# Two of fifteen PSUM evacuations moved from ScalarE to VectorE in a software-pipelined graph recurrence

## What was changed

The evacuations of x = 10 and x = 16 go from ScalarE to VectorE: DVE_X grows from five to seven groups and ACT_X shrinks from fifteen to thirteen. On VectorE, `before_tanh` moves from behind the evacuation of x = 7 to behind that of x = 10. The last `finish` of a step, once in 49 passes, moves from behind x = 13 to behind x = 16. TensorE's and ScalarE's code is otherwise the same; the waits for evacuations are counted by the two lists.

```diff
-        DVE_X = [1, 4, 7, 13, 19]
-        ACT_X = [x for x in range(NX) if x not in DVE_X]
+        DVE_X = [x for x in range(NX) if x % 3 == 1]
+        ACT_X = [x for x in range(NX) if x % 3 != 1]
...
-        assert NX == 20
+        assert (NX - 4) % 3 == 1
...
                         if x == 7:
                             before_gates(m, mh, php % 2)
-                        if x == 7:
+                        if x == 10:
                             before_tanh(m)
                         if x == 13:
                             h_less_n(m, cp)
                             new_h(m)
-                        if x == 13 and base == 0:
+                        if x == NX - 4 and base == 0:
                             finish(m, cp, sp_, r)
```

## The program it belongs to

```python
def step(h, _):
    messages = h[col] @ W_msg.T + b_msg
    agg = jax.ops.segment_sum(messages, row, num_segments=num_nodes)
    gi = agg @ W_ih.T + b_ih
    gh = h @ W_hh.T + b_hh
    i_r, i_z, i_n = jnp.split(gi, 3, axis=-1)
    h_r, h_z, h_n = jnp.split(gh, 3, axis=-1)
    r = jax.nn.sigmoid(i_r + h_r)
    z = jax.nn.sigmoid(i_z + h_z)
    n = jnp.tanh(i_n + r * h_n)
    return (1.0 - z) * n + z * h, None
h, _ = jax.lax.scan(step, relu(layernorm(x)), None, length=5)
return x + h
```

## Baseline

| | us |
|---|---|
| time, median of 3 (lowest to highest) | 4404.15 (4402.74 to 4405.5) |
| time of the profiled execution | 4405.5 |
| span of the profile | 4403.4 |
| TensorE matmuls busy | 3957.8 (90%) |
| VectorE busy | 2995.6 (68%) |
| ScalarE busy | 2770.7 (63%) |
| GpSimd busy | 2365.9 (54%) |
| ScalarE evacuations, f_ps_b + f_ps_a | 1137.1 + 990.7, mean 594 and 602 ns |
| VectorE evacuations, f_ps_a + f_ps_b | 504.4 + 339.2, mean 686 and 692 ns |

### Its profile

How to read it: one execution, slowest core, us unless ns; L and a number is a source line. 1 busy time by engine, 2 the same in 40 slices (tenths; PEclk the granted TensorE clock), 3 DMA queues, 4 the chain that set the end, 5 groups by cost and what they waited for, 6 DMA issues and landing times.

```text
span 4403.4 us, 222440 instructions
## 1 busy us (share of the span) xinstructions
PE 3957.8 (90%) x101894; PEld 3408.3 (77%) x101895; DVE 2995.6 (68%) x5441; ACT 2770.7 (63%) x5530; POOL 2365.9 (54%) x2494
## 2 busy tenths in 40 slices
PE   3657468879999999999999999999999999999998
PEld 1241356669888888888888888888888888888887
DVE  6889978856666666666666666666666666666665
ACT  4600079966666666666666666666666666666665
POOL 0000000027766666777776667776666666776665
PEclk8878779999999999999999999999999999999999
DMA  3000055556666655666665566665665665666664
GB/s 101 1 2 0 2 193 210 208 187 179 178 178 179 177 166 169 179 179 179 179 179 165 169 176 179 179 179 169 177 176 171 176 178 165 192 189 185 183 186 131
DMA packets 545805, 699.16 MB, mean 159 GB/s; under 512 B 86596, under 2 KB 488945, under 8 KB 544606
## 3 DMA queue, kind: packets, MB, share of 16 engines
q1 hardware_dynamic: 464910, 518.49, 37.2%
q0 software_dynamic: 79952, 166.38, 14.6%
HBM read 573.71 MB, written 110.82 MB: 155 GB/s over the span
## 4 chain that ended last, share of the span: by engine, by line
PE 77%; DVE 9%; ACT 6%; issue 5%; DMA 1%; DVEq 1%; SPq 0%; POOL 0%; ACTq 0%
PE f_ps_c L837 25%; PE f_ps_a L824 13%; PE f_ps_b L824 12%; PE f_ps_c L845 6%; ACT f_hr L630 3%; DVE f_ring L1051 3%; PE f_ps_d L873 2%; PE f_ps_d L874 2%; PE f_ps_d L875 2%; PE f_ps_d L879 2%; PE f_ps_d L881 2%; PE f_ps_d L880 2%; PE f_ps_c L886 2%; PE f_ps_c L856 1%; PE f_ps_c L866 1%
## 5 line engine op out<-in xcount | busy, mean ns | idle before, releaser
L563 POOL DMA_INDIRECT f_ring<-fast_hrows,f_ring x2450 | 2327.7, 950 | 1961.4 <-issue 1445.4
L837 PE MATMUL f_ps_c<-f_ring 128*32 128x256 f16 x39200 | 2003.1, 273 | 23.7 <-issue 18.4
L643 ACT CAST f_ring<-f_ps_a 128x512 f16<-128x512 f32 x1715 | 990.7, 602 | 1052.1 <-PE f_ps_a L824 1015.8
L643 ACT CAST f_ring<-f_ps_b 128x512 f16<-128x512 f32 x1960 | 1137.1, 594 | 113.2 <-PE f_ps_b L824 76.5
L837 PEld LDWEIGHTS f_ps_c<-f_ring 128*32 128x32 fp8e4 x39200 | 1105.1, 97 | 121.2 <-ACT f_ring L643 63.4
L824 PE MATMUL f_ps_a<-f_hr,f_ring 128*32 128x256 f16 x19600 | 1007.1, 274 | 17.4 <-issue 8.5
L824 PE MATMUL f_ps_b<-f_hr,f_ring 128*32 128x256 f16 x19600 | 1009.6, 273 | 6.3 <-issue 5.2
L1224 DVE CAST f_ring<-f_ps_b 128x512 f16<-128x512 f32 x490 | 339.2, 692 | 863.6 <-PE f_ps_b L824 863.6
L845 PE MATMUL f_ps_c<-f_ring 128*32 128x256 f16 x9800 | 737.1, 273 | 8.2 <-issue 7.7
L824 PEld LDWEIGHTS f_ps_a<-f_hr,f_ring 128*32 128x32 fp8e4 x19600 | 541.2, 97 | 112.2 <-issue 94.5
L824 PEld LDWEIGHTS f_ps_b<-f_hr,f_ring 128*32 128x32 fp8e4 x19600 | 564.1, 97 | 29.3 <-issue 19.2
(11 more groups left out here) (264 smaller groups left out, 5331.9 us busy)
## 6 DMA issues: line engine op xcount, KB each, us to landing
f_ring<-fast_adj_o SPq DMA_DIRECT2D x1225, 160.0 KB
f_ring<-fast_adj_e SPq DMA_DIRECT2D x980, 160.0 KB
fast_adj_o<-f_ring SPq DMA_DIRECT2D x49, 800.0 KB, 3.4
f_ring<-fast_hrows,f_ring POOLq DMA_INDIRECT x2450
fast_adj_e<-f_ring SPq DMA_DIRECT2D x49, 640.0 KB, 3.0
f_ring<-fast_deg SPq DMA_DIRECT2D x245, 128.0 KB
fast_hrows<-f_hr SPq DMA_DIRECT2D x196, 128.0 KB
fast_hrows<-f_hr SPq DMA_DIRECT2D x1, 6272.0 KB, 24.1
```

Of the source, the lines that this page charges most:

```text
L563: nc.gpsimd.indirect_dma_start(Gr[q % GRING], None, hrows[s % 2][0:GQ * 4 * P, :], bass.IndirectOffsetOnAxis(ap=idx_rows[:, c, u:u + 1], a ...
L643: nc.scalar.copy(Gx[b], X[b]).then_inc(evac_a, 1)
L837: pe.matmul(R[n % 2][32 * j:32 * j + 32, u * CW:(u + 1) * CW], lhsT=o[:, k * P + 32 * j:k * P + 32 * j + 32], rhs=kept[:, u * CW:(u + 1) * ...
```

## Measured

Run time went up by 1.2%.

| | before | after |
|---|---|---|
| time, median (lowest to highest), us | 4404.82 (4402.74 to 4409.45) | 4457.18 (4455.29 to 4459.04) |
| span of the profile, us | 4403.4 | 4454.4 |
| VectorE busy, us | 2995.6 (68%) | 3247.6 (73%) |
| ScalarE busy, us | 2770.7 (63%) | 2571.4 (58%) |
| quiet pass (lower quartile of 244 passes), us | 13.60 | 13.98 |

The change made the kernel slower: the ratio is 1.0117 (95% interval 1.01 to 1.0135), or 52 us and 1.2%. The pass times are worked out from the starts of the first matmul of L881, which stands once in each pass.

What follows compares the result with a forecast made beforehand. TensorE was taken to bound the passes. A 0.6 us stall in 245 passes makes 147 us, taken as about 0.53 us or 130 us since other delays hide part: 4534 us, slower by 3%, range 4475 to 4585 us.

Steps and rivals of the forecast that it cites:

- TensorE bounds the passes, and little is to be had from ScalarE: In each 13.60 us pass TensorE sets the time; relieving ScalarE gives back only about 0.2 us a pass.
- The gain of 60 us: At TensorE's waits for ScalarE's casts: about 0.2 us a pass, 60 us over the five steps, at most given back.
- the wait for group 10 takes the place of the one for group 11: VectorE's cast of group 10, behind L1249, ends near 3211.8, just after TensorE wants it; this stall replaces group 11's.
- the cast of group 16 comes too late for TensorE: VectorE's cast ends near 3215.5, TensorE placed the group at 3214.85: about 0.6 us stall each pass, not made up.
- the cast of group 10 pushes the whole chain through the tanh to L1268: On VectorE, L1254 moves 0.2 to 0.4 us, partly hidden in 0.31 idle; L1268's end moves from 3214.55 to about 3214.85.
- passes held up by other things hide little of it: Over 245 passes, existing delays (mean nearer 14.0 than 13.6 us) cut 0.6 to about 0.53 us, 147 to 130 us.
- The rival, that ScalarE paces the rounds: ScalarE, 1.2 us lighter each pass, paces rounds; VectorE's late casts hide behind existing stalls; about 4350 us; chance of faster 0.07.

## Looking back

### Why the size was wrong and the direction right

The five steps are 245 passes over a block of nodes. Group 16 is what round 16 of a pass expands into PSUM; it is cast, and TensorE places it three rounds later. The update of h is VectorE's L1262 to L1268, and it reads the result of ScalarE's tanh (L655).

The main cause: VectorE's cast of group 16 stands behind the update of h in VectorE's order. It ends 6.28 us after the start of the cast of group 7 (3220.56 less 3214.28), while TensorE wanted the group 5.97 us after it. TensorE therefore stands for 0.37 us in each quiet pass. With the cast of group 16 alone moved to VectorE the kernel took 4452.83 us, 45.5 us above the kernel before; with the full change but the update of h put behind that cast, it took 4416.07 us, 41 us below the changed kernel.

Two limits meet at the update. With the cast of group 16 alone moved, VectorE idles ahead of L1254 (0.31 us) and ahead of L1262 (0.14 us), where it waits for the gate work of ScalarE, and the cast ends after 6.27 us. In the changed kernel all the idle time between the two casts is 0.17 us, and none of it is ahead of L1254 or L1262. There the tanh alone does not decide any more: with the gate work that feeds the tanh (`before_tanh`) put back ahead of the cast of group 10, the tanh ended 3.76 us after the start of the cast of group 7 instead of 4.30, and L1268 still started after 5.19 us instead of 5.25.

**That TensorE bounds the passes, and little is to be had from ScalarE: right.** With the cast of group 10 alone moved, ScalarE has 0.6 us less work in each pass, and the time is the same (4406.05 against 4407.32 us). The gain of 60 us that it allowed for (245 times its 0.2 us would be 49 us; the waits of 55.3 us in 3,000 us come to 63 us in the 3,400 us of the five steps) was not tested by itself: in each run that moved the cast of group 10, a wait for VectorE took the place of the one for ScalarE.

**That the wait for group 10 takes the place of the one for group 11: right.** The medians are 0.17 and 0.18 us; the waits for casts in 3,000 us are 53.4 us for VectorE's with only group 10 moved, and 55.3 us for ScalarE's before.

**That the cast of group 16 comes too late for TensorE, in every quiet pass, and that nothing makes it up: right.** The lone move of group 16 cost 45.5 us by a median wait of 0.36 us, and with the update of h behind that cast the wait was 0.

**That the cast of group 10 pushes the whole chain through the tanh to L1268, the end of the update, by about 0.3 us, so that TensorE waits 0.6 us for group 16: wrong.** L1268 starts 5.25 us after the start of the cast of group 7 in the changed kernel (3219.53 less 3214.28) and 5.24 us before (3214.12 less 3208.88). The first half did move: the input of the tanh (L1258) starts 3.33 us after that cast instead of 3.15 (3217.61 less 3214.28; 3212.03 less 3208.88). These are the rows of VectorE before the change, with the cast of group 13 in the middle:

```profile
3212.03 0.42 DVE L1258 TENSOR_TENSOR f_ring<-f_ring 128x256 f32<-128x256 f32 x1
3212.37 0.69 DVE L1224 CAST f_ring<-f_ps_a 128x512 f16<-128x512 f32 x1
3213.20 0.42 DVE L1262 TENSOR_TENSOR f_ring<-f_hT,f_ring 128x256 f32<-128x256 f32 x1
```

But before the change the tanh was held up on ScalarE, by the cast of group 12, and not by its input. These rows of ScalarE before the change show it; the tanh is L655:

```profile
3212.17 0.59 ACT L643 CAST f_ring<-f_ps_a 128x512 f16<-128x512 f32 x1
3212.65 0.53 ACT L655 ACTIVATE f_ring<-f_ring,f_bih_sb 128x256 f32<-128x256 f32 x1
```

And these after it:

```profile
3217.05 0.58 ACT L643 CAST f_ring<-f_ps_a 128x512 f16<-128x512 f32 x1
3218.07 0.51 ACT L655 ACTIVATE f_ring<-f_ring,f_bih_sb 128x256 f32<-128x256 f32 x1 [0.44 <-issue]
```

Rid of the cast of group 10, ScalarE is done with group 12 earlier and idles 0.44 us before the tanh, which starts 3.79 us after the cast of group 7, as before (3.77). The waits of ScalarE in the changed kernel tell the same of some 200 passes (total us, times, longest):

```profile
ACT f_ring L655 <- issue: 67.3, 154, 0.4
...
ACT f_ring L655 <- DVE f_ring L1258: 24.6, 54, 0.8
```

The 0.18 us by which the input came later went into time in which it had lain ready and unused. On VectorE the cast of group 13 came later by as much, and that went into the 0.14 us of idle time ahead of L1262 (3213.20 less 3212.37 and 0.69), which is gone after the change: the slack is used up. The prediction followed the chain through VectorE alone and saw of its slack only the idle time of 0.31 us ahead of L1254, without asking what the tanh waited for on the other engine. With the push its own times gave a wait of 0.69 us (a cast that ends at 3214.85 plus 0.69 us, for a group placed at 3214.85), which it took as about 0.6. Without the push, the end of L1268 at 3214.55 plus a cast of 0.69 us is 3215.24, which is 0.39 us after TensorE placed the group before the change (3214.85); 0.37 us was measured.

**That passes held up by other things hide little of it (0.6 down to 0.53 us): wrong.** By medians the change is worth 0.37 us x 245 = 91 us, and 52 us came: 39 us were hidden, where the prediction took 17 (147 less 130). In the 174 passes of the changed kernel that reach round 19 on time the wait is 0.371 us on average, and in the 65 that reach it more than 0.1 us late it is 0.092 us; together 70.6 us over those 239 passes. The other delays shrank as well, by 0.033 us a pass up to round 19 (mean 0.168 before, 0.135 after) and by 0.038 us behind it (0.117 to 0.079), which is 17 us. That leaves 54 us, and the medians of the times differ by 52. How much of the 17 us the change itself made is not shown: these are one trace of each kernel, and in the traces of the kernels with group 10 alone moved and with the update reordered, which have no wait for group 16, the same delays were 0.156 and 0.152 us up to round 19, 0.126 and 0.099 us behind it. The mean pass before (14.02 us against 13.60 for a quiet one) had told how much such delay there is, but not that it falls on about a quarter of the passes and swallows their wait nearly whole.

**The rival, that ScalarE paces the rounds and the time falls to about 4350 us: wrong.** The lone move of group 10 would have shown a part of that, and shows none.

The Trainium skill, in TensorEngine Tiling (Array Packing), PSUM Bottleneck, advises to use both ScalarE and VectorE for the evacuation of PSUM. The kernel before does so, with 2127.8 us of casts on ScalarE and 843.6 us on VectorE. The runs show that beyond this the share of each engine did not decide here: with the same seven casts on VectorE the time was 4457 us as changed, 4416 us with the update of h behind the cast of group 16, and 4564 us (one execution) with `before_tanh` ahead of the cast of group 10.

### What to carry to other kernels

In a kernel with static instruction streams, ask of each piece of work that is moved to the less busy engine what stands ahead of it there and when that can end; idle time on average (VectorE had 32% of the span) says nothing about the place. To cost a push on a chain across engines, follow the chain on every engine it crosses and look at what each link waits for: a link that is held by its own engine's queue absorbs a later input, until that slack is used up. And take the wait from a quiet pass but its number from the distribution of the passes, since passes that are late already pay little or nothing of it.

### What the runs showed of the hardware

Some of the delays that hid the change are stops of TensorE in the middle of a group of matmuls, where the program has no wait. This is one in the kernel before, in the timeline of TensorE:

```profile
2512.47 0.27 PE L845 MATMUL f_ps_c<-f_ring 128*32 128x256 f16 x1
2514.21 0.29 PE L845 MATMUL f_ps_c<-f_ring 128*32 128x256 f16 x3 [1.46 <-issue]
```

In that trace TensorE has 64 idle stretches of over 0.3 us after the first 1,200 us. The trace names another engine or a DMA as the cause of 9, and 47 of the other 55 end between 2.2 and 2.55 us after the start of a 16 KB packet on the queue that the page of the profile calls instruction (q8); this one ends 2.34 us after it. Such packets come once in 4.6 us (646 in 3,000 us), so chance would give about 4 of 55. This points to the loading of code for the unrolled passes, but no run changed the size of the code, so it stays a reading.

The Trainium skill, in Runtime: NRT & Kernel Launch, Instruction fetch mechanics, says that an engine's code is fetched in blocks of 16 KiB by a queue of its own, and that the cost of this is mostly hidden. The size of the packets agrees; most of the 646 leave no stop of over 0.3 us behind, and the one above is 1.46 us long.
